# A two-layer transformer kernel on one core: the residual sum, the marks of the block lists and the running sums placed elsewhere

**Profile.** The page is one execution under the profiler, slowest core; times in us unless marked ns, Lnnn a source line. Parts: engine busy times, 40 slices in busy tenths (PEclk is TensorE's granted clock), DMA queues, the critical chain, the costliest instruction groups (busy, mean ns, idle before and its releaser), DMA issues.

```text
span 1080.0 us, 16653 instructions
## 1 busy us (share of the span) xinstructions
PE 940.4 (87%) x5540; PEld 808.0 (75%) x5540; DVE 667.7 (62%) x1452; ACT 390.9 (36%) x1135; POOL 545.1 (50%) x452
## 2 busy tenths in 40 slices
PE   3878898998998899899999889989558599999997
PEld 3666796887787689788778778877447588886786
DVE  4866656556654665665755366563477778555697
ACT  2323632532442153244324223422136655553221
POOL 4100380686378268647825863762221666653760
PEclk9978999999998999999999899999858699999999
DMA  5300130662264165336416442631284256694441
GB/s 187 111 1 11 31 88 10 165 141 50 66 178 93 20 140 147 61 73 165 99 28 158 103 87 55 146 64 16 50 322 161 70 170 186 183 137 132 132 127 40
DMA packets 63925, 113.48 MB, mean 105 GB/s; under 512 B 10592, under 2 KB 38752, under 8 KB 63712
## 3 DMA queue, kind: packets, MB, share of 16 engines
q0 software_dynamic: 26624, 45.11, 22.3%
q1 hardware_dynamic: 37216, 67.27, 18.7%
HBM read 84.38 MB, written 27.97 MB: 104 GB/s over the span
## 4 chain that ended last, share of the span: by engine, by line
PE 61%; DVE 19%; issue 6%; DMA 5%; POOL 5%; ACT 3%; DVEq 0%; POOLq 0%; SPq 0%
PE bank L626 14%; PE bank L680 6%; PE bank L713 5%; PE bank L1018 4%; PE bank L688 4%; PE bank L734 3%; PE bank L875 3%; PE bank L1031 3%; DMA y_sum<-y_sb,idx 3%; POOL y_sum L510 2%; DVE pbd L1538 2%; PE bank L777 2%; PE bank L850 2%; PE bank L780 2%; PE bank L1008 2%
## 5 line engine op out<-in xcount | busy, mean ns | idle before, releaser
L510 POOL DMA_INDIRECT y_sum<-y_sb,idx x128 | 191.0, 1492 | 146.8 <-DVE y_sb L1449 74.4
L500 POOL DMA_INDIRECT room<-xn_rows,idx x128 | 126.5, 988 | 142.2 <-issue 108.5
L574 POOL DMA_INDIRECT xn<-xn_rows,row_of x80 | 85.8, 1072 | 42.9 <-PE bank L1008 31.6
L680 PE MATMUL bank<-xgT,room 128*128 128x192 f32 x512 | 96.6, 333 | 0.0
L1486 DVE TENSOR_TENSOR masked<-bank,causal 128x256 f32<-128x256 f32 x128 | 53.6, 420 | 55.0 <-PE bank L734 54.6
L680 PEld LDWEIGHTS bank<-xgT,room 128*128 128x128 f32 x512 | 86.3, 195 | 1.4
L1434 DVE SCALAR_TENSOR_TENSOR sil_s<-sil_s,bank 128x192 f32<-128x192 f32 x64 | 22.7, 354 | 101.1 <-ACT sil_s L1107 74.1
L1018 PE MATMUL bank<-wres,room 128*128 x320 | 67.3, 334 | 5.5 <-ACT room L1265 5.5
L688 PE MATMUL bank<-room,hT_s 128*96 128x256 f32 x256 | 67.4, 386 | 3.1 <-DVE y_sb L1449 3.0
L1167 ACT ACTIVATE th<-bank 128x512 f32<-128x512 f32 x32 | 19.1, 598 | 139.6 <-PE bank L626 139.6
L1449 DVE TENSOR_SCALAR y_sb<-bank,slot_w 96x256 f32<-96x256 f32 x128 | 55.5, 473 | 21.2 <-PE bank L688 20.9
(11 more groups left out here) (294 smaller groups left out, 2475.3 us busy)
## 6 DMA issues: line engine op xcount, KB each, us to landing
room<-in_w SPq DMA_DIRECT2D x64, 384.0 KB, 3.4
wres<-in_w SPq DMA_DIRECT2D x4, 2560.0 KB, 20.3
y_rows<-room SPq DMA_DIRECT2D x80, 128.0 KB, 2.5
wvg_sb<-in_wvg SPq DMA_DIRECT2D x8, 512.0 KB, 6.1
wqks_sb<-in_wqks SPq DMA_DIRECT2D x8, 384.0 KB, 4.7
wst<-in_wsw SPq DMA_DIRECT2D x8, 384.0 KB, 3.1
xn_rows<-xn SPq DMA_DIRECT2D x2, 1024.0 KB, 11.8
wo_raw<-in_wo SPq DMA_DIRECT2D x8, 256.0 KB
```

The lines of the kernel that those rows point to most:

```text
L500: g.indirect_dma_start(xg[0:HC, n % RING, h, :], None, xn_rows, bass.IndirectOffsetOnAxis(ap=idx[0:HC, 2 * n + h:2 * n + h + 1], axis=0)). ...
L510: g.indirect_dma_start(y_sum, bass.IndirectOffsetOnAxis(ap=idx[0:HC, 2 * n + h:2 * n + h + 1], axis=0), y_sb[0:HC, n % RING, h, :], None, ...
L574: g.indirect_dma_start(bx[:, n % RX, :], None, xn_rows1, bass.IndirectOffsetOnAxis(ap=row_of[:, n:n + 1], axis=0)).then_inc(s_bx[n % RX], 16)
L680: last = mm(GU[:, gu * CAP:(gu + 1) * CAP], wex[:, n % RING, w:w + P], xgT[:, n % 2, k, :], start=k == 0, stop=k == KD - 1)
```

**Old kernel.**

| | before |
|---|---|
| time, median of 3 | 1082.2 us |
| profiled execution, own time / span | 1081.75 us / 1080.0 us |
| TensorE matmuls busy | 940.4 us (87%) |
| VectorE busy | 667.7 us (62%) |
| ScalarE busy | 390.9 us (36%) |
| GpSimd busy | 545.1 us (50%) |
| mean granted clock of TensorE | 0.949 |
| chain that ended last | PE 61%, DVE 19%, issue 6%, DMA 5%, POOL 5%, ACT 3% |

**Reference program.**

```python
# layer 1: attention with 16 heads in slots (pairs of heads in the kernel), 64 experts, top 8
z = cumlogsumexp(s); p = exp(s - z)
ok = causal(q, k) @ p;  pv = softmax(ok);  o = causal(pv, p) @ v
o = o * rsqrt(mean(o * o) + 1e-5) * g_norm_weight * (g * sigmoid(g))
x = x + o @ Wo + sum_e c_e * (silu(xn @ w1_e) * (xn @ w3_e)) @ w2_e
# layer 2: running sums over the tokens, 32 experts, top 6, and a shared expert
w = exp(k);  y = sigmoid(q) * (cumsum(w * v) / (cumsum(w) + 1e-6))
x = x + (xn + (u * silu(g)) @ w_out.T)           # u, g from y @ w_swiglu.T
x = x + routed(xn) + shared(xn)
```

**Patch.** In layer 1 the experts are spread over fewer tiles: they end with tile 8 of the last pair and not with tile 12. The residual takes `moe` in four pieces in the last four steps of its second loop. The squares of that loop, in all pairs, read the copy `o_sb` and not the bank, and come after the copy of the state; the copy alone now releases the bank. In layer 2 the marks `block_hot` are made by one comparison on VectorE and multiplied by the token's number on GpSimd. The four running sums become 16 in the steps of the block loop; the steps that use them come 13 steps later. Buffers of the block loop move from `vv` to `wv` and `xn`, and its ring of gathered rows has 6 places instead of 8.

```diff
-FIRST_EXPERT_PAIR, LAST_EXPERT_TILE = 1, 12
+FIRST_EXPERT_PAIR, LAST_EXPERT_TILE = 1, 8
-RX = 8
+RX = 6
 # buffers of the block loop
-        by = vv[:, 0:RY * D].rearrange("p (r d) -> p r d", r=RY)
-        bsil = vv[:, RY * D:RY * D + 2 * F1].rearrange("p (a f) -> p a f", a=2)
...
+        bsil = wv[:, 2 * D:2 * D + 2 * F1].rearrange("p (a f) -> p a f", a=2)
...
+        by = [wv[:, 5 * D + r * D:6 * D + r * D] for r in range(RY - 2)] + [xn[:, r, :] for r in range(RX, TT)]
 # GpSimd, layer 2
-            pool.wait_ge(s_qms, 1)
-            g.tensor_tensor(pw[:], ss[:], neg_half[:], ALU.pow).then_inc(s_qpw, 1)
+            for c in range(TT):
+                if c == 5:
+                    pool.wait_ge(s_qms, 1)
+                    g.tensor_tensor(pw[:], ss[:], neg_half[:], ALU.pow).then_inc(s_qpw, 1)
+                pool.wait_ge(s_hot, c + 1)
+                g.tensor_tensor(block_hot[c % 2], block_hot[c % 2],
+                                token_f[:, c:c + 1].unsqueeze(2).broadcast_to([P, TOP1, BLOCKS]), ALU.mult).then_inc(s_number, 1)
 # TensorE, layer 2
                 pe.wait_ge(s_hot, c + 1)
+                pe.wait_ge(s_number, c + 1)
 # ScalarE, second loop of every pair
-                    copy(o_sb[:, c, :], OUT[:, 0:D])
-
-                    A(ok[:, c, :], OUT[:, 0:P], ACT.Square, accum_out=ss[:, 2 * c:2 * c + 1])
-                    A(th_rows[:, c, :], OUT[:, P:2 * P], ACT.Square,
-                      accum_out=ss[:, 2 * c + 1:2 * c + 2]).then_inc(s_oA, 1)
+                    copy(o_sb[:, c, :], OUT[:, 0:D]).then_inc(s_oA, 1)
                     if c < TT - 1:
                         state(7 + c, sv_sb[:], ST[:, 0:D])
+                    act.wait_ge(s_oA, pair.at(TT, c + 1))
+                    A(ok[:, c, :], o_sb[:, c, 0:P], ACT.Square, accum_out=ss[:, 2 * c:2 * c + 1])
+                    A(th_rows[:, c, :], o_sb[:, c, P:2 * P], ACT.Square,
+                      accum_out=ss[:, 2 * c + 1:2 * c + 2]).then_inc(s_sq, 1)
 # ScalarE, ahead of the block loop
-            act.wait_ge(s_yc, 2)
 # VectorE, layer 1
+                    if wo_name == "wo_end":
+                        dve.wait_ge(s_added, i + 1)
...
-                dve.wait_ge(s_oA, pair.at(TT, TT * k))
+                dve.wait_ge(s_sq, pair.at(TT, TT * k))
...
                     if not pair.last:
                         reciprocal_z(c)
+                    elif c >= 4:
+                        two = slice(2 * (c - 4), 2 * (c - 4) + 2)
+                        if c == 4:
+                            dve.wait_ge(s_moe, 16)
+                            dve.wait_ge(s_gD, pair.taken(pair.use("wo", 3))[1])
+                        V.tensor_tensor(acc[:, two, :], acc[:, two, :], moe[:, two, :], ALU.add).then_inc(s_added, 1)
...
-                    dve.wait_ge(s_moe, 16)
-                    dve.wait_ge(s_gD, pair.taken(pair.use("wo", 3))[1])
-                    link(V.tensor_tensor(acc[:], acc[:], moe, ALU.add))
 # VectorE, marks of layer 2
-                for k in range(TOP1):
-                    last = V.tensor_scalar(block_hot[c % 2][:, k, :], upto128[:, 0:BLOCKS], block_at[:, c, k:k + 1],
-                                           token_f[:, c:c + 1], ALU.is_equal, ALU.mult)
-                last.then_inc(s_hot, 1)
+                V.tensor_tensor(block_hot[c % 2], upto128[:, 0:BLOCKS].unsqueeze(1).broadcast_to([P, TOP1, BLOCKS]),
+                                wide(block_at[:, c, 0:TOP1], BLOCKS), ALU.is_equal).then_inc(s_hot, 1)
 # VectorE, running sums
-            for k in range(KD):
-                dve.wait_ge(s_t3e, 8)
-                V.tensor_tensor_scan(wcum[:, k * T:(k + 1) * T], ones[:], wcT[:, k, :], 0.0, ALU.mult, ALU.add)
-            for k in range(KD):
-                dve.wait_ge(s_t3e, 12)
-                V.tensor_tensor_scan(kvcum[:, k * T:(k + 1) * T], ones[:], kvT[:, k, :], 0.0, ALU.mult, ALU.add
-                                     ).then_inc(s_yc, 1)
+            def cumulate(step):
+                src, dst = ((wcT, wcum), (kvT, kvcum))[step // 8]
+                k, part = step // 4 % 2, step % 4
+                n = T // 4
+                dve.wait_ge(s_t3e, 8 + 4 * (step // 8))
+                first = 0.0 if part == 0 else dst[:, k * T + part * n - 1:k * T + part * n]
+                link(V.tensor_tensor_scan(dst[:, k * T + part * n:k * T + (part + 1) * n], ones[:, 0:n],
+                                          src[:, k, part * n:(part + 1) * n], first, ALU.mult, ALU.add))
...
-                if 2 <= s < 42:
-                    y_step((s - 2) // 5, (s - 2) % 5)
+                if s < 15:
+                    cumulate(s + 1)
+                elif s < 55:
+                    y_step((s - 15) // 5, (s - 15) % 5)
```

More of the change, by code:

```diff
@@ L282, in build @@
         bxT = wv[:, 0:2 * D].rearrange("p (a k t) -> p a k t", a=2, k=KD)
-        by = vv[:, 0:RY * D].rearrange("p (r d) -> p r d", r=RY)
-        bsil = vv[:, RY * D:RY * D + 2 * F1].rearrange("p (a f) -> p a f", a=2)
-        bh = vv[:, RY * D + 2 * F1:RY * D + 4 * F1].rearrange("p (a f) -> p a f", a=2)
-        bhT = vv[:, RY * D + 4 * F1:RY * D + 4 * F1 + 2 * P].rearrange("p (a t) -> p a t", a=2)
+        bsil = wv[:, 2 * D:2 * D + 2 * F1].rearrange("p (a f) -> p a f", a=2)
+        bh = wv[:, 2 * D + 2 * F1:2 * D + 4 * F1].rearrange("p (a f) -> p a f", a=2)
+        bhT = wv[:, 2 * D + 4 * F1:2 * D + 4 * F1 + 2 * P].rearrange("p (a t) -> p a t", a=2)
+        by = [wv[:, 5 * D + r * D:6 * D + r * D] for r in range(RY - 2)] + [xn[:, r, :] for r in range(RX, TT)]
         names = """s_x s_c s_pool s_dve s_var s_rstd s_xn s_xT s_xTe s_lg s_sh s_ex s_comb s_gw s_wqks s_wvg s_wo s_wos
-            s_gfull s_gD s_gA s_e s_eb s_rT s_sc s_mask s_out s_okD s_oA s_st s_stc s_sub s_pv s_th s_ms s_pw s_on
-            s_att s_chosen s_rank s_slot s_xnd s_zero s_rowhot s_colhot s_list0 s_colid s_idx s_flag s_flagi s_prob s_probd s_keep s_moe
+            s_gfull s_gD s_gA s_e s_eb s_rT s_sc s_mask s_out s_okD s_oA s_sq s_st s_stc s_sub s_pv s_th s_ms s_pw s_on
+            s_att s_chosen s_rank s_slot s_xnd s_zero s_rowhot s_colhot s_list0 s_colid s_idx s_flag s_flagi s_prob s_probd s_keep s_moe s_added
             s_T s_Te s_gus s_sl s_hs s_ys s_ye s_w8
@@ L292, in build @@
             s_yc s_eid s_eidr s_eoff s_wres s_bT s_bxT s_bgu s_bsl s_bh s_bhT s_bhTc s_by s_byc s_w1 s_yadd
-            s_du s_ds s_dh s_dd s_dhi s_dlo s_tot s_yh s_yl s_xn1 s_hot s_list s_row s_yd""".split()
+            s_du s_ds s_dh s_dd s_dhi s_dlo s_tot s_yh s_yl s_xn1 s_hot s_number s_list s_row s_yd""".split()
         (s_x, s_c, s_pool, s_dve, s_var, s_rstd, s_xn, s_xT, s_xTe, s_lg, s_sh, s_ex, s_comb, s_gw, s_wqks, s_wvg, s_wo,
-         s_wos, s_gfull, s_gD, s_gA, s_e, s_eb, s_rT, s_sc, s_mask, s_out, s_okD, s_oA, s_st, s_stc, s_sub, s_pv, s_th,
+         s_wos, s_gfull, s_gD, s_gA, s_e, s_eb, s_rT, s_sc, s_mask, s_out, s_okD, s_oA, s_sq, s_st, s_stc, s_sub, s_pv, s_th,
          s_ms, s_pw, s_on, s_att, s_chosen, s_rank, s_slot, s_xnd, s_zero, s_rowhot, s_colhot, s_list0, s_colid, s_idx,
-         s_flag, s_flagi, s_prob, s_probd, s_keep, s_moe, s_T, s_Te, s_gus, s_sl, s_hs, s_ys, s_ye, s_w8,
+         s_flag, s_flagi, s_prob, s_probd, s_keep, s_moe, s_added, s_T, s_Te, s_gus, s_sl, s_hs, s_ys, s_ye, s_w8,
          s_qkv, s_qkve, s_qms, s_qpw, s_thw, s_wvv, s_t3, s_t3e, s_rqk, s_done, s_gates, s_tick, s_wh, s_wl, s_xh, s_xl,
          s_yc, s_eid, s_eidr, s_eoff, s_wres, s_bT, s_bxT, s_bgu, s_bsl, s_bh, s_bhT, s_bhTc, s_by, s_byc, s_w1, s_yadd,
-         s_du, s_ds, s_dh, s_dd, s_dhi, s_dlo, s_tot, s_yh, s_yl, s_xn1, s_hot, s_list, s_row, s_yd) = map(sem, names)
+         s_du, s_ds, s_dh, s_dd, s_dhi, s_dlo, s_tot, s_yh, s_yl, s_xn1, s_hot, s_number, s_list, s_row, s_yd) = map(sem, names)
         s_we = [sem(f"s_we{i}") for i in range(RING)]
@@ L410, in block_store @@
                 sp.wait_ge(s_byc, n + 1)
-                sp.dma_start(y_rows1[n * P:(n + 1) * P, :], by[:, n % RY, :]).then_inc(s_bst[n % RY], 16)
+                sp.dma_start(y_rows1[n * P:(n + 1) * P, :], by[n % RY]).then_inc(s_bst[n % RY], 16)
             sp.wait_ge(s_xn, 2 * TT)
@@ L1780, in block_y @@
                     dve.wait_ge(s_bst[n % RY], 16 * (n // RY))
-                V.tensor_copy(by[:, n % RY, :], bank[6 + n % 2][:, 0:D]).then_inc(s_byc, 1)
+                V.tensor_copy(by[n % RY], bank[6 + n % 2][:, 0:D]).then_inc(s_byc, 1)
             for s in range(-1, BLOCKS + 1):
```

**Forecast.** The prediction took TensorE to bound most of the kernel, with the change acting where it waits. Its terms, -7 - 1 - 1.3 - 3.5 + 3 = -9.8 us, gave 1072.4 us, range 1067 to 1078 us.

**After the run.** The kernel now needs 1.2% more time.

The kernel became slower: 1092.3 us (median of 4 runs, 1089.68 to 1094.52) against 1081.55 us before, a ratio of 1.0118 with a 95% interval of 1.0088 to 1.0148 (the two medians divided give 1.0099, inside it). The profiled execution took 1089.68 us.

What follows compares the result with a forecast made beforehand.

Steps and rivals of the forecast that it cites:

- the earlier end of the experts: Layer 1: some 3 us of expert matmuls leave holes of the last pair's second loop for loops where TensorE is full.
- Seven steps shorter by 0.5 us each: Last pair's second loop: the state's copy starts 0.26 us behind the output's instead of 0.78 us, gaining 3.5 us.
- 1.3 us of the sum with the experts off the path: Last pair: the 2.30 us sum leaves the path between root mean square and normalising; about 1.3 us was exposed.
- The running sums: Layer 2: sums of 4.47 and 4.37 us, cut into 16 pieces inside the block loop, let it start about 7 us earlier.
- The marks: Layer 2: one 0.65 us comparison replaces six taking 1.39 us per tile; ScalarE's tanh starts only about 1 us earlier.
- Layer 2 as a whole: Layer 2's terms together: 7 us from the earlier block loop and 1 us from the earlier tanh.
- The strongest way to the other side: Layer 2: GpSimd's multiplications take 3 us each beside busy VectorE, lists some 12 us late, about 1086 us; slower had chance 0.04.

**Why the prediction failed: the denser experts were priced by TensorE's work alone.**

**The step that failed.** The prediction priced the earlier end of the experts at 3 us, as their matmuls moved into loops where TensorE is full. It looked at TensorE alone. The experts over 103 tiles in place of 107 also crowd GpSimd's queue, which in each pair must issue the gathers and additions of about ten experts and make the low parts of the next weights between them. With the spread changed alone the kernel took 1095.3 us against 1078.5 us beside it, 16.8 us slower: this one number of the diff is the cause of the slowdown. With the whole change, TensorE waits twice, 8.5 us together, for a product of GpSimd (the low part of the weights for slots, keys and queries) that it did not wait for before; GpSimd, issuing for 20 us with no pause of more than 0.3 us, delivered the second one 4.3 us late. Part of what keeps its queue is not work: its waits for the landing of its own earlier additions grew from 32.9 to 51.7 us.

The stretch of pairs 1 to 7, from the end of pair 1's first loop to the start of the last second loop, became 20.5 us longer. By kernel, with the time at the lower clock level (1.2 GHz) worked out from the granted clock of slices of 4 us:

| kernel | stretch, us | TensorE without matmul, us | waits for GpSimd's low part, us | at 1.2 GHz, us |
|---|---|---|---|---|
| before | 594.6 | 52.5 | 0 | 24 |
| squares moved alone | 591.9 | 48.9 | 0 | 27 |
| the change without its spread | 592.9 | 50.4 | 0 | 28 |
| the change | 615.1 | 60.1 | 8.5 | 44 |
| its spread alone | 611.1 | 58.7 | 7.9 | 41 |
| 103 tiles, begun and ended four later | 614.3 | 57.0 | 2.8 | 41 |
| the end at tile 10 | 616.8 | 62.6 | 18.9 | 55 |
| the change, subtractions on VectorE | 604.5 | 52.6 | 0 | 41 |

So of the 20.5 us, 7.6 us are time without a matmul, about 10 us are clock (half of the 20 us more at the lower level), and the 2.7 us left are the 3 us of the prediction, 16 more matmuls.

**That it is GpSimd's queue was tested, and holds for half of the stretch.** With two subtractions per pair moved from GpSimd to VectorE and all the rest of the change kept, the waits for the low part were gone, TensorE stood without a matmul for 52.6 us, as before the change, and the stretch was 10.6 us shorter. The kernel took 1077.5 us, 1.0 us under the kernel before beside it, where the change as it was had been 10.8 us over. The stretch still was 9.9 us longer than before; the kernel as a whole came out even because the last stage was 4.8 us and layer 2 5.5 us shorter than before. The time at the lower clock level stayed at 41 us. Every dense spread has 41 us or more of it and the three traces with the old spread 24 to 28 us, so it comes with the denser spread, but not by the late low part alone; what else lowers the clock stays open. Waits for gathers, about 9 us, were in the kernel before as well, and stayed in both.

Before the change GpSimd delivered the low part 3.6, 6.4, 1.1, 1.7 and 4.0 us ahead of its use in pairs 2 to 6; after it, in two of these pairs, with nothing to spare. Open is also how much each pair loses by the exact order of the steps: with the end at tile 10 the kernel lost 21.2 us, with the end at tile 8 alone 16.8 us, with 103 tiles begun and ended four tiles later 20.3 us.

**The last pair: the sum right, in part by luck, and tied to the spread.** Seven steps shorter by 0.5 us each and 1.3 us of the sum with the experts off the path, 4.8 us together, were forecast; from the start of the second loop to the end of the normalisation the stage shrank from 28.6 to 23.8 us. The terms are not what they were said to be. The copy of the state came 0.35 us sooner behind that of the output, and not 0.5 us. The seven steps still gained 3.4 us, as the experts had left this loop: with the spread alone they lasted 2.47 us each, with both 2.12 us, and before the change 2.47 to 3.06 us. The sum took 1.8 us of the path: it ran from 769.1 to 771.4 us, and the power beside which it was thought to run had ended at 769.7 us. What set its start was the load of the experts' results, 2.5 us after the root mean square was done. So with the squares moved alone the stage stayed at 28.6 us, and the kernel took 1079.95 us against 1078.5 us, no difference that can be measured. With the spread alone the load came in time, but the sum then ran beside the power, which took 4.92 us instead of 2.93 us, and the stage was 28.1 us. The prediction took the two gains and the cost of the denser spread as terms of one sum; the first two need the third.

**The running sums: too large.** The block loop was to start 7 us earlier. Counted from the start of the marks (the comparisons that sort the tokens into blocks), its first result came 5.2 us earlier and its last, which in the trace of before began at 981.8 us and not at 975 us, 4.0 us. TensorE reads the first 16 weight offsets into registers only when it reaches the loop; in the chain of waits after, 1.2 us of "issue" stand ahead of the first transpose, which nothing was waiting for while the sums ran. Another 1.2 us are lost inside the loop. There TensorE waited 4.0 us, six times, for gathered rows, which it did not before; whether the shorter ring of these rows or their later start is behind it, and whether the sums in VectorE's steps cost too, was not tried.

**The marks: no gain.** One comparison costs 0.65 us alone, as forecast, but 1.44 us beside GpSimd's multiplication, which itself takes 1.64 us beside VectorE and 0.99 us alone. The power of 3.6 us, placed behind the fifth product, began 3.4 us after its input was ready and holds up the sixth product. Counted from the start of the marks, the tanh starts after 16.6 us where it was 16.2 us, and the list of rows stands after 22.6 us where it was 20.3 us; the forecast was the tanh 1 us earlier. How much of this is the slower operations and how much the place of the power was not tried. The Trainium skill, "GPSIMD Engine Reference", Specifications, says that GpSimd's SBUF interfaces are shared with VectorE, with contention when VectorE's instruction has two SBUF inputs; the trace agrees, with 1.44 against 0.65 us and 1.64 against 0.99 us. A comparison of 128x768 that had begun just before the product kept its 0.95 us.

**Layer 2 as a whole** was to gain 8 us from the end of the last normalisation on, and gained 1.9 us: 3.6 us behind the start of the marks, less 1.7 us ahead of it. The 1.7 us are spread between executions, as this part, which the change leaves as it was, took 46.8 to 51.9 us in the eight traces. From the marks to the end the five traces with the old layer 2 took 253.3 to 256.6 us and the three with the new one 250.6 to 252.5 us, about 3 us less in the mean. With all of the change but the denser spread the kernel took 1077.6 us against 1078.5 us, a gain inside its uncertainty.

**The strongest way to the other side** named GpSimd too, but in layer 2 and by products of 3 us, which took 1.64 us at most; the slowdown came with the denser spread, in layer 1.

**What to carry to other kernels.**

When work of several engines is packed into fewer steps, count the queue of each engine in a step, its stops for its own transfers too, and not only the busiest engine: GpSimd was busy for half of the span, and yet its product for TensorE was ready only 1.1 us ahead of its use in one pair. Look for an in-order queue that mixes background transfers with a product that the busiest engine reads, and give the product to an engine with room; with two subtractions per pair on VectorE the kernel went from 10.8 us over the kernel before to 1.0 us under it. Terms of one change need not add up: ask of each whether it pays with the others absent.

**What the runs showed of the hardware that was not expected.**

A wait of TensorE cost more than itself: behind one of 4.3 us the matmuls of 512 columns took 1.05 us per pair instead of 0.63 us until 547.3 us, the granted clock being 0.57 there. But the time at the lower level did not go back with that wait: in pairs 1 to 7 it was 24 us before, 44 us after, and still 41 us with the late product gone. A comparison of 128x480 on VectorE went from 0.65 to 1.44 us beside a product on GpSimd, and the product from 0.99 to 1.64 us. The power of 128x16 on GpSimd took 4.92 us beside VectorE's sum of 128x2048, and 2.93 us where it ran nearly alone. GpSimd's first gather of the block loop took 4.50 us (3.29 us before the change), the next ones 0.98 and 0.96 us.
